# Last group of a batch: the accumulated tile is summed in the output product's PSUM bank and gated from there

## What was changed

In the last group of each batch, the addition of `pO` and `acc` now writes into the PSUM bank `pO` and not into `acc`; right behind it, at the same place of the step, a multiplication reads `pO` and the gate tile and writes `fg`. Before, that multiplication stood in the middle of the step after, ahead of the subtraction that makes `sl`, and read `acc`. The semaphore `v_acc`, for which TensorE waits ahead of its next write to `pO`, is now counted up by the multiplication, and GpSimd's last addition waits for it too. The number of VectorE instructions on tiles stays the same.

```diff
-            def product(j, c):
+            def finished(j, c):
                 k = j * CH + c
-                dve.wait_ge(v_acc, after((j + 1) * GROUPS * CH - CH + c))
-                dve.wait_ge(fin_in[k % 2], (k // 2 + 1) * 32)
-                q = fg[k % 2][:, :]
-                tt(q, acc[:, c * 512:(c + 1) * 512], q, ALU.mult).then_inc(fin_m, 1)
+                t = (j + 1) * GROUPS * CH - CH + c
+                dve.wait_ge(pe_o, after(t)); dve.wait_ge(v_acc, after(t - 1))
+                tt(pO[:, :], pO[:, :], acc[:, c * 512:(c + 1) * 512], ALU.add).then_inc(fin_s, 1)
+                dve.wait_ge(fin_in[k % 2], (k // 2 + 1) * 32); dve.wait_ge(fin_s, after(k))
+                tt(fg[k % 2][:, :], pO[:, :], fg[k % 2][:, :], ALU.mult).then_inc(v_acc, 1)
...
                     if s < KEPT:
                         weighted_lo(K + s)
-                    if end and s >= 2:
-                        product(j, s - 2)
-                    if begin and j > 0 and s < 2:
-                        product(j - 1, CH - 2 + s)
-                        if s == 1:
-                            dve.wait_ge(fin_m, after(j * CH - 1))
-                            nc.vector.memset(acc[:, (CH - 1) * 512:CH * 512], 0.0)
+                    if begin and j > 0 and s == 1:
+                        dve.wait_ge(v_acc, after(T - 1))
+                        nc.vector.memset(acc[:, (CH - 1) * 512:CH * 512], 0.0)
...
-                    if not (first and s == 0):
+                    if end and s > 0:
+                        finished(j, s - 1)
+                    elif begin and j > 0 and s == 0:
+                        finished(j - 1, CH - 1)
+                    elif not (first and s == 0):
                         accumulate(t - 1, (s - 1) % CH, begin and s > 0)
...
-            product(BATCH - 1, CH - 2)
-            accumulate(ALL_STEPS - 1, CH - 1, False)
-            product(BATCH - 1, CH - 1)
+            finished(BATCH - 1, CH - 1)
...
             def finish(j, c):
                 k = j * CH + c
-                pool.wait_ge(fin_m, after(k))
+                pool.wait_ge(v_acc, after((j + 1) * GROUPS * CH - CH + c))
```

More of the change, by code:

```diff
@@ L255, in build @@
             sem("gl_" + n) for n in ("ax", "ax_hi", "ax_lo", "pe", "z", "clamp", "exp", "ln", "sigm", "gated")]
-        fin_m, fin_a = sem("fin_mul"), sem("fin_add")
+        fin_s, fin_a = sem("fin_sum"), sem("fin_add")
         block = ctx.enter_context(nc.Block())
@@ L1077, in _ @@
         def _(dve):
-            credit(dve, dve_sems + [ln_stat, ln_mv, ln_xn, ln_xl, ax_lo, gl_z, gl_c, fin_m])
+            credit(dve, dve_sems + [ln_stat, ln_mv, ln_xn, ln_xl, ax_lo, gl_z, gl_c, fin_s])
             tt = nc.vector.tensor_tensor
```

## What the kernel has to compute

```python
xn = _layernorm(x)
s = _L0_attn_ref(xn, ...)      # ends in: y.reshape(B, L, H * D) @ Wo.T
g = _silu(_L0_ffn_ref(xn, ...))
x = x + s * g
```

## Baseline

| | |
|---|---|
| median of 3 runs | 1865.56 us (1864.85 to 1867.83) |
| the profiled execution: its time, its span | 1863.11 us, 1861.2 us |
| mean granted TensorE clock | 0.992 |
| TensorE busy | 1812.7 us (97%), 8264 matmuls |
| VectorE busy | 1293.1 us (69%), 2515 instructions |
| ScalarE busy | 1233.8 us (66%) |
| GpSimd busy | 1319.0 us (71%) |
| load of a gate tile `fg`, from issue to landing | median 3.4 us, 16 times |
| load of an input tile `fx`, from issue to landing | median 3.8 us, 16 times |

### Its profile

The page is one execution under the profiler, slowest core; times in us unless marked ns, Lnnn a source line. Parts: engine busy times, 40 slices in busy tenths (PEclk is TensorE's granted clock), DMA queues, the critical chain, the costliest instruction groups (busy, mean ns, idle before and its releaser), DMA issues. The chain is left out here.

```text
span 1861.2 us, 29196 instructions
## 1 busy us (share of the span) xinstructions
PE 1812.7 (97%) x8264; PEld 1448.5 (78%) x8264; DVE 1293.1 (69%) x2515; ACT 1233.8 (66%) x2395; POOL 1319.0 (71%) x1073
## 2 busy tenths in 40 slices
PE   7889999999999999999999999999999999999995
PEld 6767878788888788878787878788888887878774
DVE  4676667677776676767677767777667676766674
ACT  4565667666766766677666766666676667766663
POOL 3246767687777767777688868777776777767674
PEclk9999999999999999999999999999999999999998
DMA  7322211121211112121443212121221212121112
GB/s 259 109 84 69 57 53 57 52 62 34 68 51 56 62 45 62 34 78 39 130 147 100 77 52 63 35 68 51 56 62 45 62 34 79 39 62 56 51 63 85
DMA packets 69804, 127.83 MB, mean 69 GB/s; under 512 B 7552, under 2 KB 8400, under 8 KB 69744
## 3 DMA queue, kind: packets, MB, share of 16 engines
q1 hardware_dynamic: 69024, 125.33, 21.7%
q0 software_dynamic: 720, 1.77, 0.3%
HBM read 114.23 MB, written 12.85 MB: 68 GB/s over the span
## 5 line engine op out<-in xcount | busy, mean ns | idle before, releaser
L493 PE MATMUL pO<-wh,yq 128*128 128x512 f32 (+1 forms) x1029 | 346.7, 398 | 5.6 <-POOL yq L1450 5.6
L1450 POOL TENSOR_TENSOR yq<-yw,yq 128x512 fp32r<-128x512 f32 x128 | 208.5, 1629 | 151.8 <-ACT yq L795 147.6
L1445 POOL TENSOR_TENSOR yw<-yw,s 128x512 f32<-128x512 f32 x128 | 164.8, 1288 | 187.3 <-ACT yw L795 187.3
L1460 POOL TENSOR_TENSOR wl<-raw,wh 128x512 fp32r<-128x512 f32 x214 | 272.7, 1296 | 0.0
L1095 DVE SCALAR_TENSOR_TENSOR pS<-pS,scal,dec 128x128 f32<-128x128 f32 x512 | 144.9, 351 | 167.0 <-PE pS L493 135.6
L493 PE MATMUL pQ<-xh,wh 128*128 128x512 f32 (+1 forms) x516 | 251.4, 487 | 0.0
L493 PEld LDWEIGHTS pO<-wh,yq 128*128 128x128 f32 (+1 forms) x1029 | 194.5, 189 | 51.9 <-issue 6.0
L493 PE MATMUL pG<-xh,wh 128*128 128x512 f32 (+1 forms) x516 | 213.3, 413 | 0.0
L493 PE MATMUL pG<-xh,wl 128*128 128x512 f32 (+1 forms) x516 | 203.7, 395 | 0.0
L493 PE MATMUL pO<-wl,yq 128*128 128x512 f32 x512 | 203.0, 397 | 0.0
L493 PE MATMUL pG<-xl,wh 128*128 128x512 f32 (+1 forms) x516 | 202.0, 391 | 0.0
(11 more groups left out here) (233 smaller groups left out, 4443.3 us busy)
## 6 DMA issues: line engine op xcount, KB each, us to landing
raw<-wstream SPq DMA_DIRECT2D x224, 256.0 KB, 2.9
gb<-decay_rows SPq DMA_DIRECT2D x128, 256.0 KB, 3.2
acc<-x SPq DMA_DIRECT2D x16, 256.0 KB, 9.2
fg<-gate_layer SPq DMA_DIRECT2D x16, 256.0 KB, 3.4
fx<-x SPq DMA_DIRECT2D x16, 256.0 KB, 3.8
out<-fg SPq DMA_DIRECT2D x16, 256.0 KB, 2.0
x_hi<-xh SPq DMA_DIRECT2D x2, 1024.0 KB, 6.4
x_lo<-xl SPq DMA_DIRECT2D x2, 1024.0 KB, 9.6
```

What stands on the lines that cost most here:

```text
L493: return nc.tensor.matmul(o, l, r, start=start, stop=stop)
L1445: tt(heads(yw[:, :]), heads(yw[:, :]), chunk_of(s_v, s), ALU.mult).then_inc(g_t, 1)
L1450: tt(yl[:, :], yw[:, :], yh[:, :].bitcast(F32), ALU.subtract).then_inc(g_yl, 1)
L1460: tt(slab(wl, k), part(raw, slot), slab(wh, k).bitcast(F32), ALU.subtract).then_inc(w_lo_done, 1)
```

## Expected

The prediction took TensorE to bound the kernel, with VectorE's chain to `decl` on the path only in the last four steps. There 4 x 0.25 = 1.0 us more gave 1866.5 us, range 1864.5 to 1868.8 us.

## Timing with the edit

Change in run time: +0.23%.

The changed kernel takes 1869.54 us (median of 20 executions, 1866.55 to 1872.50), the kernel before 1865.53 us beside it (20 executions, 1864.11 to 1871.88). The ratio is 1.0023, with a 95% interval of 1.0017 to 1.0029: slower by 4.0 us. The forecast was 1866.5 us within 1864.5 to 1868.8 us, so the loss is four times the forecast one and the time lies above the range.

A forecast was written before the change was run, and what follows sets the result against it.

The forecast's parts named there:

- A multiplication behind the addition overruns the 0.47 us gap ahead of the state update by 0.25 us: Near the end, on VectorE: addition's start to multiplication's end takes 0.72 us, so state update, scores and `decl` move by 0.25 us.
- This happens ahead of each of the four waiting steps: 1.0 us: Last four steps, where TensorE waits for `decl`: each wait grows by 0.25 us, 1.0 us in all.
- The full steps take the overrun up: First batch's last group and first four steps of the last group: 1.4 us of slack takes 0.25 us without a trace.
- Taking the multiplication out of the middle of a step frees nothing on the path: Middle of a step: it stood ahead of the square's low part, which TensorE reads only after the whole output product; nothing gained.
- The sum is 4 x 0.25 = 1.0 us: Last four steps: the whole forecast loss, 0.25 us for each; the very last addition and multiplication add nothing.
- The strongest way to a slower end is an overrun paid in all 16 tiles: Full steps too: about 0.25 us or more per tile, plus stalls, gives 1870 us; slower by over 0.2% had chance 0.06.

## Looking back

### Why the prediction missed the size

**Main cause.** The changed kernel is 4.0 us slower because, in the last four steps and the last output product, more of TensorE's work runs at the lower level of its granted clock, 1.2 GHz and not 2.4 GHz. In these steps no projections are left to make ahead, and TensorE waits about 3 us in each for VectorE's `decl`, the low part of the decayed scores, which its attention product reads. In the two profiled executions the clock over this stretch was 0.77 of full speed after the change and 0.86 before, and the same 127 matmuls were busy for 38.04 us and not 33.40 us; the stretch grew by 5.55 us. With TensorE kept busy there by 48 idle matmuls the clock stood at 0.98 in both kernels, and the change cost 0.7 us (1861.29 against 1860.63 us), the size of the longer waits alone (certain to about 0.8 us to either side, an estimate from the spread of 11 executions each). Both kernels got faster by this, the kernel before by 4.3 us. The profiled execution of the kernel before is a quick one, 2.4 us under its median; but the clock averaged over the whole kernel is also 0.990 in the mean of 81 executions of the kernel before, 0.987 in that of 20 of the changed one, and 0.993 to 0.994 in both with the idle matmuls. How much of the last steps falls to the lower clock varies from one execution to the next, and what sets it is open in part (below).

Point by point:

- *A multiplication behind the addition overruns the 0.47 us gap ahead of the state update by 0.25 us.* Right. The state update starts 0.25 us later after the addition's start, and TensorE's waits went from 2.80 to 3.07 us.
- *This happens ahead of each of the four waiting steps: 1.0 us.* Nearly. Three waits grew by 0.27 us, 0.8 us in all. The first of the four stayed at 3.29 us, as VectorE's gap ahead of that state update was 0.91 us and held the multiplication.
- *The full steps take the overrun up.* Right. In the last group of the first batch `decl` ends 1.41 us ahead of its reader after the change, 1.42 us before. From the fourth step to the first waiting one the four traced kernels with the first batch changed took 1605.7 to 1605.8 us, and four without that 1606.2 to 1606.7 us.
- *Taking the multiplication out of the middle of a step frees nothing on the path.* Wrong at the start of the second batch, by a little. There it took 1.35 us and held up the subtraction that the sum of squares waits for; the gap on TensorE ahead of the sum of squares fell from 0.52 to 0.23 us, and four steps together from 53.06 to 52.37 us, of which the rest isn't traced. The median doesn't show this gain.
- *The sum is 4 x 0.25 = 1.0 us.* This is the step that failed. It priced a longer wait of TensorE as a delay, at unchanged speed of the matmuls behind it: the granted clock is no term of the sum, so it was put at nothing without a reason. In the medians the clock made some 3.3 of the 4.0 us, and the delay 0.7 us. The profile had the warning: of three steps with like work in the kernel before, one took 9.59 us at a clock of 0.98 and two took 10.75 and 10.84 us at 0.87 and 0.86. So each of these steps had 1.2 us hanging on the clock, more than the whole sum, and after the change they took 11.27, 12.44 and 11.28 us. With the clock held up the whole stretch of the kernel before took 47.82 us and not 52.56 us, so 4.7 us of it were the clock's already.
- *The strongest way to a slower end is an overrun paid in all 16 tiles.* The time of this rival, 1870 us, was nearly met (1869.5 us), its mechanism was not: the middle of the kernel runs at full clock with TensorE busy throughout (1639.7 of 1640 us) and got no longer, and the change in the first batch alone, with TensorE kept busy at the end, stands where the kernel before stands with the same matmuls (0.9974 and 0.9973 of the plain kernel before).

The Trainium skill, page "TensorE: Matmul & The Clock Gate", section "The HAM clock gate (the 'warmup' mystery)", says that the throttled clock is the default and that activity releases it. The traces agree: the clock is 1.00 from 165 to 1805 us, where TensorE is never idle for long, 0.86 and 0.77 behind waits, and 0.98 with the waits filled.

**What sets how much of the last steps runs slowly** is answered in part only. The change in the last batch alone costs 3.7 us (1.7 to 5.0 us), so what it does in the last steps is enough for nearly the whole loss. Three overruns of VectorE added to the kernel before, and nothing else, lengthened the waits by 0.5 us and cost 2.8 us (0.4 to 3.7 us): that points to the longer waits, but doesn't exclude that they cost no more than their length. Longer waits aren't needed for a loss: the change in the first batch alone, which saves TensorE 0.6 us and leaves the last waits as they were, costs 2.3 us (0.6 to 3.9 us). 0.58 us of idle matmuls ahead of the last steps, with all waits as before, cost 2.6 us (0.2 to 3.7 us), where the bare work isn't excluded either. In the eight profiled executions without idle matmuls in the waits, one of each kernel, the stretch from the first waiting attention product to the end took 52.6 to 58.4 us at a clock of 0.86 to 0.76; in the three with them it took 47.8 to 49.0 us at 0.98 to 0.95. The obvious reading is that the kernel before reaches its last steps at a favourable moment and any shift loses it. But when the kernel with the change in the first batch alone was given its 0.6 us of work back, it took 1869.61 us, not 1865 us. So this reading, as a matter of arrival time after the prologue, fell. The prologue's own length varies too: up to the fourth step the profiled executions took 202.4 to 207.0 us with an unchanged prologue. Intervals of some 1.7 us to either side on runs of 11 or 12 executions don't allow the shares to be split further, and that stays open.

### What to carry to other kernels

Here a wait of TensorE cost no more than its length only with the clock held up. Where the rows show a granted clock under 1 behind waits, price a change there by steps of the same work at either clock (here 9.6 and 10.8 us, and up to 12.4), and widen the range by that on both sides. And a stretch in which TensorE waits on a short chain through other engines can be worth more by filling the waits with idle matmuls (here 4 to 8 us) than by moving single instructions in the chain.

### What the runs showed of the hardware

- The clock's answer to like waits isn't the same each time. Behind waits of 2.80 us steps of the same work took 9.59 us and 10.84 us in one execution of the kernel before, and 12.22 us in one with 0.58 us of work added ahead. The medians hide a scatter of this size: the 20 executions of the kernel before spread over 7.8 us. Much of it comes from the last steps: of executions in one job, those of the kernel before spread over 6.6 us and those with the waits filled over 2.4 us (33 and 11 executions).
- A few idle matmuls, 48 in all, that do nothing for the result made the kernel before 4.3 us faster (ratio 0.9973, 0.9964 to 0.9982).
- VectorE's multiplication was slowed by GpSimd with both inputs in SBUF and not with one in PSUM. The 16 multiplications, first in the kernel before, then after (ns, least, median and most; first and last start):

```profile
L1183 DVE TENSOR_TENSOR fg<-acc,fg x16: 681/990/1547, 933.7 to 1856.8; 128x512 f32<-128x512 f32 x16
```

```profile
L1184 DVE TENSOR_TENSOR fg<-pO,fg x16: 690/692/692, 927.5 to 1863.1; 128x512 f32<-128x512 f32 x16
```

The Trainium skill, page "SBUF — State Buffer", section "Terms", describes a pair of SBUF ports that VectorE and GpSimd share, held by one of them for a whole instruction. The two rows agree with that, the multiplication from `acc` taking up to 1.55 us beside a GpSimd instruction. In the kernel before twelve of the sixteen started while a GpSimd instruction ran, and each of them ended 0.54 to 0.56 us after that instruction did, whatever its own start: for one, GpSimd's `q` ended at 1015.64 us and the multiplication at 1016.19 us. The other four took 0.68 or 0.69 us. In the kernel after six started beside a running GpSimd instruction and took 0.69 us like the rest. The change thus made the multiplications shorter by 0.3 us in the median; no run here measures what that is worth by itself.
